# Three layer norms split over their neighbouring stages, the router moved into the experts' stage, and weight and key splits moved into the query projection

### What does this kernel compute?

```python
x = x + bidaf(layernorm(x), ctx, w_sim, b_sim, W_qv, b_qv)      # feats(4*512) @ W_qv + b_qv
x = x + causal(layernorm(x), Wq, bq, Wk, bk, Wv, bv, Wo, bo)    # softmax(q k / sqrt(512)) v @ Wo + bo
x = x + experts(layernorm(x), router_w, router_b, ...)          # 8 routed (best 2 by softmax gate) + 2 shared
x = x + cross(layernorm(x), ctx, ctx, mask, Wq, bq, Wk, bk, ..) # 16 heads, 1601 keys a batch
x = x + diff_attention_and_mlp(x) ; x = x + ternary_ffn(layernorm(x))
```

### Which lines change?

All three norms become `TileNorm`s with two groups of four tiles. The first group is done in the stage before (merge, pj1, the last expert), the second in the stage after (pj0, the experts' first, pj2), between products. ACT, not DVE, does the normalising step of the first group (`scale`). Activations are kept in two buffers of four tiles (`Halves`), so that a stage can begin on the first four. Wq is loaded in the merge stage; Wo is split in pj0; the router's weights and the first expert's are loaded in the causal stage and split in pj1; the router's logits and gates are computed among the first expert's units; the cross layer's Wq, Wk and Wv are loaded during the experts, Wq is split in the last expert, Wk, Wv and the first key group in pj2. The clearing of semaphores moves onto POOL inside pj0 and pj2. The last expert runs its units and output tiles in another order. The buffers of the held stages are allocated from the other end of SBUF. No product is added or left out.

```diff
 class TileNorm:
+    def scale(self, act, t):
+        for g, (t0, t1) in enumerate(self.groups):
+            if t0 <= t < t1:
+                act.wait_ge(self.shift_ready, g + 1)
+        if t >= self.ring:
+            act.wait_ge(self.turned_ready, t - self.ring + 1)
+        self.nc.scalar.activation(self.y[:, t % self.ring, :], self.x[:, t, :], ACT.Identity, bias=self.shift[:, t:t + 1],
+                                  scale=self.rstd[:, 0, t:t + 1]).then_inc(self.normed, 1)
...
 def bidaf_merge_stage(...):
             # SP
+                sp.dma_start(w_raw[:, 0], Wq.rearrange("(k p) n -> p k n", p=P)).then_inc(wq_loaded, 16)
             # DVE, in add(t), and in its loop over t
+                    dve.wait_ge(added, t + 1)
+                    norm.gather(dve, t)
...
+                    if t in (5, 6):
+                        norm.low(dve, 2 * t - 10)
+                        norm.low(dve, 2 * t - 9)
                     add(t)
+                    if t == 3:
+                        norm.invert(dve, 0)
             # ACT, in its loop over t
+                    if t == 3:
+                        norm.load_table(act)
+                    if t == 4:
+                        norm.root(act, 0)
+                        for n in range(4):
+                            norm.scale(act, n)
+                    if t >= 6:
+                        norm.high(act, 2 * t - 12)
+                        norm.high(act, 2 * t - 11)
             # PE, in its loop over t
                     merge(t, HC_PART)
+                    if t in (5, 6):
+                        norm.turn(pe, 2 * t - 10)
...
+                    merge(t, HH_PART)
+                    if t in (5, 6):
+                        norm.turn(pe, 2 * t - 9)
+                    merge(t, HB_PART)
...
 def project_stage(...):   # norm: second group of the norm ahead; feeds: first group of the next; first: split weights
             # ACT, job 0 with norm
+                        norm.root(act, 1)
+                        if n_bias:
+                            act.wait_ge(bias_ready, 1)
+                        keep(j, 0)
+                        keep(j, 1)
+                        norm.high(act, 4)
+                        norm.high(act, 5)
+                        keep(j, 2)
+                        norm.high(act, 6)
+                        norm.high(act, 7)
+                        keep(j, 3)
...
+                            following.weight_highs(act)
+                            keep(j, 4)
+                            keep(j, 5)
+                            following.first_highs(act)
+                            keep(j, 6)
+                            keep(j, 7)
             # DVE, after the bias has come
+                    norm.invert(dve, 1)
+                    for t in range(4, TILES):
+                        norm.apply(dve, t)
+                    for t in range(4, TILES):
+                        norm.low(dve, t)
+                    following.weight_lows(dve)
+                    following.first_lows(dve)
             # PE
+                        if norm is not None and j == 0 and u == 4:
+                            pe.wait_ge(norm.lo_ready, TILES)
...
+                        if norm is not None and j == 0 and u in (1, 2):
+                            norm.turn(pe, 2 * u + 2)
+                            norm.turn(pe, 2 * u + 3)
+                        if feeds is not None and u in (5, 6):
+                            feeds.turn(pe, 2 * u - 10)
+                            feeds.turn(pe, 2 * u - 9)
...
 def experts_stage(nc, x_sb, ident, start, routed, shared, cross):
             # ACT, end of expert 0
+                silu(0, 3)
+                act.wait_ge(diff_ready, 1)
+                nc.scalar.activation(e1[:], diff[:], ACT.Exp).then_inc(e1_ready, 1)
+                high(0, 3)
             # DVE, expert 0 from unit 2, and the last expert
+                gated(0, 2)
+                choose()
+                low(0, 2)
+                gated(0, 3)
+                low(0, 3)
+                weigh()
+                take_gate(0)
+                outputs(0)
...
+                gated(LAST, 0)
+                gated(LAST, 1)
+                low(LAST, 0)
+                low(LAST, 1)
+                dve.wait_ge(gate_ready, N)
+                for t in range(4):
+                    finish(t)
+                feeds.invert(dve, 0)
+                gated(LAST, 2)
...
+                for t in range(4, TILES):
+                    finish(t)
             # PE
+                logits(0)
+                units(0, 0)
+                for t in range(4, 7):
+                    norm.turn(pe, t)
+                unit(0, 1, 0)
+                norm.turn(pe, 7)
+                unit(0, 1, 1)
+                pe.wait_ge(norm.lo_ready, TILES)
+                pe.wait_ge(lT_ready, 1)
+                logits(1)
+                units(0, 2)
...
+                units(0, 3)
+                pe.wait_ge(lg_ready, 1)
+                outputs(0)
+                with pe.Fori(1, LAST) as n:
                     expert(n)
+                units(LAST, 0, 1)
+                outputs(LAST, 4)
+                units(LAST, 2)
+                feeds.turn(pe, 0)
+                feeds.turn(pe, 1)
+                units(LAST, 3)
+                feeds.turn(pe, 2)
+                feeds.turn(pe, 3)
+                for m in range(HC):
+                    for t in range(4, TILES):
+                        pe.wait_ge(feeds.lo_ready, t - 3)
...
 class CrossLoads:
     def load_first(self, sp):
+        sp.dma_start(self.x_kept, self.x_sb[:]).then_inc(self.x_stored, 16)
         sp.wait_ge(self.x_stored, 16)
+        sp.wait_ge(self.norm.normed, TILES)
...
 def cross_attention_stage(...):
-                act.wait_ge(loads.wk_loaded, 16)
-                split_hi(nc, wk_hi[:], w_raw[:, 0]).then_inc(w_hi_ready, 1)
...
-                for j in range(2):
-                    highs(0, j)
-                act.wait_ge(loads.wv_loaded, 16)
-                split_hi(nc, wv_hi[:], w_raw[:, 1]).then_inc(w_hi_ready, 1)
+                highs(0, 1)
                 act.wait_ge(small_loaded, 32)
                 act.wait_ge(cleared, CLEARED)
                 highs(0, 2)
```

More of the change, by code:

```diff
@@ L897, with project_stage @@
 FEATURES, TOKENWISE, RESIDUAL = range(3)
-def project_stage(nc, stage, a_hi, a_lo, jobs, prefetch=None, source=None, pieces=None):
+def project_stage(nc, stage, a_hi, a_lo, jobs, prefetch=None, weights=None, first=None, loaded=False, norm=None, feeds=None,
+                  ahead=None, warm=None, clear=False, following=None):
     N = len(jobs)
     UNITS = 8
-    row_pieces = pieces or [[(0, k * P, P)] for k in range(KC)]
+    pieces = 0 if first is not None else KC
     with ExitStack() as ctx:
@@ L923, in project_stage, with high_of, low_of, unit @@
         biased = [j[2] is not None for j in jobs]
+        sources = [W for _, W, _, _, _ in jobs] + ([ahead] if ahead is not None else [])
+        if norm is not None:
+            norm.turned = norm_turned
+        if feeds is not None:
+            feeds.turned = norm_turned
+        def high_of(j):
+            return first[0] if first is not None and j == 0 else w_hi[:, j % 2]
+        def low_of(j):
+            return first[1] if first is not None and j == 0 else w_lo[:, j % 2]
+        def unit(j, u):
+            return (u % KC, u // KC) if norm is not None and j == 0 else (u // HALVES, u % HALVES)
         def stored_before(j):
@@ L1381, in _, with expert, finish @@
-                expert(N - 1, False)
+                        add(n, t)
+                def expert(n):
+                    take_gate(n)
+                    split2(n)
+                    for u in range(UNITS):
+                        gated(n, u)
+                        if u:
+                            low(n, u - 1)
+                    low(n, UNITS - 1)
+                    outputs(n)
+                def finish(t):
+                    add(LAST, t)
+                    dve.wait_ge(added, TILES * LAST + t + 1)
+                    feeds.gather(dve, t)
@@ new lines, in _ @@
+                norm.invert(dve, 1)
+                link(nc.vector.memset(gates[:, :, EXPERTS:N], 1.0))
+                split2(0)
+                gated(0, 0)
+                for t in range(4, 7):
+                    norm.low(dve, t)
+                low(0, 0)
+                norm.low(dve, 7)
+                gated(0, 1)
+                low(0, 1)
+                gated(0, 2)
[4 more added lines that the diff above has]
+                weigh()
@@ new lines, in _ @@
+                take_gate(0)
+                outputs(0)
+                with dve.Fori(1, LAST) as n:
+                    expert(n)
+                take_gate(LAST)
+                split2(LAST)
+                cross.query_low(dve)
+                gated(LAST, 0)
[3 more added lines that the diff above has]
+                dve.wait_ge(gate_ready, N)
+                for t in range(4):
+                    finish(t)
```

(11 more changed lines are left out.)

719 lines of the change are left out of this document (425 added, 294 removed).

### Where does the old version spend its time?

The page is one execution under the profiler, slowest core; times in us unless marked ns, Lnnn a source line. Parts: engine busy times, 40 slices in busy tenths (PEclk is TensorE's granted clock), DMA queues, the critical chain, the costliest instruction groups (busy, mean ns, idle before and its releaser), DMA issues. The chain is left out here.

```text
span 3199.5 us, 55477 instructions
## 1 busy us (share of the span) xinstructions
PE 2904.0 (91%) x23526; PEld 2287.4 (71%) x23532; DVE 1641.0 (51%) x3406; ACT 1137.1 (36%) x1803; POOL 83.8 (3%) x67
## 2 busy tenths in 40 slices
PE   6998987699998999999999999999999977789655
PEld 3444866588876888888888888888888866668522
DVE  4334433444444555555555555555555465764586
ACT  2112221222213433443433444334434332623384
POOL 0002000000000000000000000000000013010000
PEclk9999988899998999999999999999999988789877
DMA  7885010111113110111110111101111017511300
GB/s 271 310 293 205 1 43 17 40 47 52 39 34 122 37 40 21 38 45 45 32 35 24 45 45 37 40 20 40 45 45 35 28 57 152 68 34 46 118 1 27
DMA packets 170096, 213.84 MB, mean 67 GB/s; under 512 B 56064, under 2 KB 109312, under 8 KB 168976
## 3 DMA queue, kind: packets, MB, share of 16 engines
q1 hardware_dynamic: 148784, 206.40, 21.1%
q10 hardware_dynamic: 21088, 4.20, 0.9%
HBM read 197.97 MB, written 10.49 MB: 65 GB/s over the span
## 5 line engine op out<-in xcount | busy, mean ns | idle before, releaser
L69 PE MATMUL xa_J<-xa_c_hi,xa_wk_hi 128*128 128x402 f32 x1024 | 364.8, 356 | 5.9 <-DVE xa_c_lo L84 5.9
L1721 DVE CUSTOM_DVE_ANT_0 xa_pr<-xa_S,xa_m 128x402 f32<-128x402 f32 x512 | 271.1, 572 | 166.0 <-PE xa_S L1878 166.0
L71 PE MATMUL xa_J<-xa_c_hi,xa_wk_lo 128*128 128x402 f32 x1024 | 354.5, 346 | 0.0
L70 PE MATMUL xa_J<-xa_c_lo,xa_wk_hi 128*128 128x402 f32 x1024 | 354.5, 346 | 0.0
L69 PE MATMUL xa_J<-xa_wv_hi,xa_c_hi 128*128 128x512 f32 (+1 forms) x832 | 335.5, 403 | 0.0
L71 PE MATMUL xa_J<-xa_wv_hi,xa_c_lo 128*128 128x512 f32 (+1 forms) x832 | 327.3, 393 | 0.0
L70 PE MATMUL xa_J<-xa_wv_lo,xa_c_hi 128*128 128x512 f32 (+1 forms) x832 | 327.2, 393 | 0.0
L1606 ACT ACTIVATE xa_kT<-xa_J,cl_bk 128x402 f32<-128x402 f32 x256 | 152.1, 594 | 456.5 <-PE xa_J L71 453.3
L1748 DVE TENSOR_TENSOR cl_v<-xa_J,cl_bv 128x512 f32<-128x512 f32 (+1 forms) x208 | 143.6, 690 | 260.1 <-PE xa_J L71 222.4
L1622 ACT ACTIVATE xa_pr<-xa_pr,xa_nm 128x1608 f32<-128x1608 f32 x128 | 208.6, 1632 | 94.9 <-DVE xa_nm L1737 94.9
L69 PEld LDWEIGHTS xa_J<-xa_c_hi,xa_wk_hi 128*128 128x128 f32 x1024 | 193.0, 188 | 67.5 <-ACT xa_kT L1606 39.6
(11 more groups left out here) (439 smaller groups left out, 5381.5 us busy)
## 6 DMA issues: line engine op xcount, KB each, us to landing
bl_rows<-in_ctx SPq DMA_DIRECT2D x40, 1024.0 KB, 8.9
main_x<-in_ctx_cols SPq DMA_DIRECT2D x192, 201.0 KB, 2.6
bl_cols<-in_ctx_cols SPq DMA_DIRECT2D x24, 1024.0 KB, 10.5
main_x<-in_ctx_cols SPq DMA_DIRECT2D x64, 197.5 KB, 3.2
moe_raw<-in_L_ffn_routed_w SPq DMA_DIRECT2D x24, 512.0 KB, 3.9
main_qoT<-in_L_attn_W SPq DMA_DIRECT2D x16, 512.0 KB, 3.5
bl_early<-in_ctx SPq DMA_DIRECT2D x8, 768.0 KB, 12.4
ternx_raw<-in_L_ffn_w SPq DMA_DIRECT2D x4, 1024.0 KB, 8.0
```

Of the source, the lines that this page charges most:

```text
L69: pe.matmul(out, w_hi, x_hi, start=first, stop=False)
L70: pe.matmul(out, w_hi, x_lo, start=False, stop=False)
L71: return pe.matmul(out, w_lo, x_hi, start=False, stop=last)
L1721: nc.vector.tensor_tensor_reduce(out=pr[:, r, ks], in0=S[:, r, 0:KG], in1=m[:, ks], scale=1.0, scalar=NEVER, op0=ALU.add, op1=ALU.max, acc ...
```

### How fast was the old version?

| | |
|---|---|
| time, median of 3 runs | 3198.08 us (3197.14 to 3198.8) |
| the profiled execution's own time | 3201.31 us |
| its span, from the first to the last instruction | 3199.5 us |
| mean granted PE clock over the span | 0.951 |
| busy share of the span: PE, DVE, ACT, POOL | 91%, 51%, 36%, 3% |

### Faster or slower?

The kernel now needs 1.8% less time.

The kernel after took 3141.44 us (median of four runs, 3139.76 to 3144.53) against 3198.44 (3197.14 to 3200.49) of the kernel before: a ratio of 0.9823, 95% interval 0.9808 to 0.9839. Forecast were 3138 and a range of 3126 to 3153. The span of the profiled execution fell by 61.5 us, from 3199.5 to 3138.0.

A forecast was written before the change was run, and what follows sets the result against it. PE bounds merge and experts' loop but waits in five seams (91.5 us, 27.3 of PE work). Gains 16.8 + 31.8 + 15.3 = 63.9, less 2.5 for clock and 1.4 for hand-overs, give 60.0 off 3198.08: 3138, range 3126 to 3153.

The forecast's parts named there:

- Seam 1: Merge to projections, last merge product to pj0's last: 89.4 us before, 72.6 after, gain 16.8.
- The bias wait of 1.0: In pj0, the second group waits for the bias DMAs, making normalised tiles 4 and 5 some 1.0 us late for PE.
- a tile of the merge longer than 11.4 us: In the merge, a sign listed as showing the prediction wrong.
- Seams 2 and 3: pj1, router and first expert: 103.5 us before, 27.3 + 44.4 = 71.7 after, gain 31.8.
- The causal stage, put at 0: Causal stage: only five loads added on an SP that was idle, so 0 us.
- Seams 4 and 5: Last expert's start (X) to the first four key tiles: X + 97.7 before, X + 82.4 after, gain 15.3.
- rival (1): Clock falls in every new gap and waits in two experts double, giving back 7.5 + 4 us: 3149; chance 0.22.
- 2.5 was taken off in all: Deduction from the summed gain for one fall of the clock in the shorter gaps (3.1, 3.2, 2.8, 3.2 us).
- other than 33.3: Experts' loop: an expert not taking 33.3 us was listed as a sign of the prediction being wrong.
- Rival (2): Bias and key loads early, DVE waits hidden: 1.0 + 3.2 + 1.3 + 2.8 us back, no clock lost: 3128; chance 0.13.
- (3): Second groups' chains hold PE like the old norms, 15, 24 and 16 idle us in pj0, expert 0, pj2: 3198; chance 0.02.
- (4): PE, cut into by transposes and waits, never regains full clock in pj0, pj1, expert 0, pj2: 3238; chance 0.03.

The follow-up runs named there:

- e3: Kernel after, with ACT's splits of the third key group behind its first two key-tile copies instead of ahead of them; 3137.3 us, ratio 0.9797.
- e7: Kernel after, with half of the last expert's third unit (12 products) ahead of its first four output tiles; 3143.0 us, ratio 0.9812.
- e5: Kernel after, with the output projection's bias row loaded in the causal stage instead of at the projection's start; 3139.9 us, ratio 0.9802.
- e4: Kernel after, with the splits of cross weights and first key group put back at the start of the cross attention; 3144.6 us, ratio 0.9825.
- e1: Kernel before, with 32 unused bytes ahead of the expert's weight tiles; 3193.39 us against 3199.64, ratio 0.9979.
- e2: Kernel after, with 32 bytes of room ahead of the weight tiles, taking them off a multiple of 64; 3149.9 us, ratio 0.9838.
- e10: Kernel after, with 32 unused bytes ahead of the first experts' tile, so tokens and weights both start 32 bytes off; 3141.8 us, ratio 0.9816.
- e9: Kernel after, with e3, e5, e6, e7 and e11 together plus 32 bytes of room ahead of the router's operand tiles; 3126.54 us, ratio 0.9777.
- e11: Kernel after, with statistics of the last expert's last four tiles moved to the start of DVE's work in the query projection; 3139.1 us, ratio 0.9813.
- e12: Kernel after, with load and split of Wo put back at the start of the output projection; 3146.3 us, ratio 0.9835.
- e6: Kernel after, with the router's Exp ahead of expert 0's last Silu and the gates ahead of that unit's product; 3140.6 us, ratio 0.9811.

### Why was the prediction right, step by step?

**Seam 1** (72.6 forecast, 74.0 measured). The merge grew by 1.75 us (forecast 1.6), and PE started 3.2 us behind it (3.1). The bias wait of 1.0 did not come: PE never stood in pj0, nor did it in e3 and e7, whose pj0 ran at the full clock (67.2 and 67.4 us from first to last product). In its place the clock was low behind the gap, a mean of 0.76 over the 24 products from 422.9 to 430.0, 7.1 us for 5.4. The mark "a tile of the merge longer than 11.4 us" was set wrongly, since a tile with the mixing of the next was 13.6 us before; tiles 5 and 6 took 14.5.

**Seams 2 and 3** (gain 31.8 forecast, 29.1 measured). Router and expert 0 took 44.42 us, forecast 44.4, with the one wait where it was put. The error is in pj1, 30.5 from its first product to the router's, forecast 27.0. The step that failed is "the router's and expert 0's splits stand ahead of the first add on DVE, about 5 us, less than the first two units": I left out that DVE's bias wait stands ahead of them, though I had counted the same wait in seam 1, and the splits themselves took 9.3. e5 shows the wait, and measures 2.2 us. The 1.3 us left to 27.0 are not traced; e5's pj1 ran its first 12 or so products at the lower clock. The causal stage, put at 0, came out 0.9 us shorter, inside its scatter.

**Seams 4 and 5** (X + 82.4 forecast, X + 87.1 measured). Up to pj2's start the waits were as forecast, but the products behind the wait of 2.8 us ran at the lower clock (0.43 us apart), which made X + 44.8 of X + 43.0. pj2 ended at X + 70.2 (70.0 with its hand-over). The third key tile came at X + 79.8 (78), for the reason given, and then ran low: the third and fourth took 7.3 us where those of e3 take 4.5. "Gain 15.3" is off by the clock, not by the mechanism; e3 shows that the wait and the clock behind it are 5.8 us together. What the prediction did not draw from its own numbers is that the early splits were then worth little: e4 puts them at 2.0 to 3.6.

**Clock, rival (1).** It fell in three of the four new gaps. The windows behind them (pj0, the last expert, the third and fourth key tiles):

```profile
422.90:430.00 7.10, 7.08 (x24) 5.74 (x25) 5.29 (x20) 1.70 (x4) 0.00 (x0) 0.76 0.19 37
884.50:890.00 5.50, 5.47 (x17) 4.42 (x18) 2.27 (x4) 0.71 (x2) 0.00 (x0) 0.69 0.01 3
950.40:957.70 7.30, 7.29 (x25) 7.23 (x26) 0.11 (x1) 1.04 (x2) 0.00 (x0) 0.58 0.35 118
```

The falls cost 1.7, 1.6 (eight products 0.2 us longer) and 2.8 (7.3 - 4.5), where 2.5 was taken off in all: the term for the clock was too small by 3.6. The rival's 7.5 for three falls was nearer; its total (3149) still lies 8 us above the result, because the waits that it doubled did not double and the loop gave 4.6. Expert 0's gap is the exception, below. The Trainium skill's TensorE: Matmul & The Clock Gate, HAM oscillation, says that bursts with waits between them start at half rate; the trace agrees for three gaps, except that in pj0 the products slowed down only about 1 us after PE had begun again.

**The loop.** "The loops of experts 1 to 8 and the batches keep their instructions" is true of PE in the loop, and 0 for the experts was wrong by 4.6. An expert of 32.74 us is also one of the prediction's own signs of being wrong ("other than 33.3"). The term that failed is the pace of the products, carried over from the kernel before as if it hung on the instructions alone; e1, e2 and e10 show that it hangs on the place of the tiles. That 60.0 forecast stands against 61.7 is luck in this part: the seams gave 4.9 less than the forecast after its deduction, and the loop's 4.6 and a scatter of 2.0 make up for it.

**The others.** Rival (2), waits hidden, is out: of its four waits only the bias's 1.0 stayed away. (3) and (4) did not occur: in the list of waits no second group's chain holds PE, the first group's holds it for 1.9 us in pj1, and PE regained the full clock within 24 products each time. Slips in the sums change nothing: by its own 55 idle us (15, 24 and 16) rival (3) should have read 3193 and not 3198, 23.6 - 21.8 is 1.8 and not 1.9, and the PE work in the five seams is 27.4 and not 27.3. The keys landed as forecast, the last piece at X + 60.5 (X + 61), ahead of the end of Wv's split at X + 63.7.

### What carries over to other kernels?

When a stage's start is moved forward, follow the next two or three products as well: here half or more of what one early split gained was lost again at a copy queued behind a late load, and reordering that one engine's queue was worth more than the split. List for each in-order queue the first wait at each stage's head, and what stands behind it; the bias wait was seen in one stage and missed in the next. And when tiles move, compare the distance of products in stages that were not changed: a gain there does not belong to the idea under test.

### What did the runs show that I had not expected?

Products with 128 x 512 operands started 0.233 us apart when the two operands lay 32 bytes apart within 64 (before, e2) and 0.227 when they lay alike (after, e1, e10): 0.6 us per expert at an unchanged clock of 1.00. In after and e10 the wider distance also stands in the first nine or so products behind each change between hidden layer and output tiles, and in e1 it does not, which may be why they take 32.74 per expert and e1 32.64. e9's 32 bytes were to bring these operands to one place as well; they gave 32.69, half of the difference, and the rest is open.

The same wait of 3.1 us in expert 0, with the same instructions ahead of it, was followed by the full clock in five profiles (after, e4, e7, e10, e11: router and expert 0 in 44.4 us) and by the lower one in four (e3, e5, e12: 45.8 to 46.0, products 0.43 us apart; e2: 46.4, with its slower products). The wait of 3.2 us ahead of pj0 was followed by the lower clock in all but e3 and e7. The wait of 2.8 us in the last expert was followed by the lower clock in all nine profiles that have it, and pj2 began at X + 44.8 in all of them but e11, which moves that start, and e2 (45.3). A gap's length alone did not decide.

An Exp as the last table function ahead of the loop put table loads into it: ACT was busy 79.6 us in after's loop and 60.3 in those of e6 and e9, where a Silu comes last (15 loads of 1.28 us; in e6 the earlier place of the Exp and the gates is the only edit). They cost nothing here, since PE was busy throughout.
